# Two Strassen pairs of units, (20,21) and (26,27), in place of three in the second layer of a two-layer preactivation stack

**Trace summary.** The page is one execution under the profiler, slowest core; times in us unless marked ns, Lnnn a source line. Parts: engine busy times, 40 slices in busy tenths (PEclk is TensorE's granted clock), DMA queues, the critical chain, the costliest instruction groups (busy, mean ns, idle before and its releaser), DMA issues.

```text
span 368.8 us, 4499 instructions; the slowest of 8 cores (367.3 to 368.8 us)
## 1 busy us (share of the span) xinstructions
PE 347.2 (94%) x1527; PEld 287.0 (78%) x1527; DVE 320.5 (87%) x561; ACT 221.4 (60%) x343; POOL 83.4 (23%) x64
## 2 busy tenths in 40 slices
PE   0199999999999999999999999999999999999996
PEld 0077788888888888888888888888888888888885
DVE  1698899999999999998478879999999999699942
ACT  0759757773686555544535475786855776486532
POOL 0032705000007970005573323300030001300000
PEclk9999999999999999999999999999999999999999
DMA  8999997000000000000000004232063304530093
GB/s 200 327 325 290 333 304 245 30 0 0 3 0 1 2 0 3 0 1 0 2 0 0 2 0 146 85 137 93 2 225 116 116 0 151 193 115 0 2 329 126
DMA packets 19175, 35.95 MB, mean 97 GB/s; under 512 B 1616, under 2 KB 1872, under 8 KB 19152
## 3 DMA queue, kind: packets, MB, share of 16 engines
q1 hardware_dynamic: 19152, 35.66, 29.9%
HBM read 18.88 MB, written 16.78 MB: 97 GB/s over the span
## 4 chain that ended last, share of the span: by engine, by line
PE 89%; SPq 5%; DMA 4%; DVE 1%; issue 0%; ACT 0%
PE acc L530 29%; PE acc L531 29%; PE acc L532 29%; SPq L406 5%; DMA ring<-x 4%; SPq L412 1%; PE acc L545 0%; PE acc L544 0%; PE acc L543 0%; DVE input_stats L808 0%; DVE x_parts L959 0%; ACT acc L799 0%; DVE ring L1192 0%; DVE w_lo L876 0%; DVE centre L811 0%
## 5 line engine op out<-in xcount | busy, mean ns | idle before, releaser
L530 PE MATMUL acc<-x_parts,w_lo 128*128 128x512 f32 x436 | 169.8, 389 | 0.9 <-ACT early_sums L637 0.5
L531 PE MATMUL acc<-x_parts,w_hi 128*128 128x512 f32 x436 | 169.6, 389 | 0.0
L532 PE MATMUL acc<-x_parts,w_hi 128*128 128x512 f32 x436 | 169.6, 389 | 0.0
L583 ACT ACTIVATE x_parts<-ring,moments 128x512 fp32r<-128x512 f32 x95 | 65.6, 718 | 53.8 <-PE acc L532 39.0
L530 PEld LDWEIGHTS acc<-x_parts,w_lo 128*128 128x128 f32 x436 | 81.9, 188 | 18.7 <-issue 0.9
L959 DVE SCALAR_TENSOR_TENSOR x_parts<-ring,moments,x_parts 128x512 fp32r<-128x512 f32 x104 | 87.0, 868 | 9.6 <-ACT x_parts L583 7.7
L532 PEld LDWEIGHTS acc<-x_parts,w_hi 128*128 128x128 f32 x436 | 81.9, 188 | 17.0
L531 PEld LDWEIGHTS acc<-x_parts,w_hi 128*128 128x128 f32 x436 | 81.9, 188 | 16.8
L653 ACT ACTIVATE acc<-acc,bias 128x512 f32<-128x512 f32 x63 | 40.4, 656 | 15.4 <-PE acc L532 15.0
L966 DVE TENSOR_TENSOR ring<-ring,acc 128x512 f32<-128x512 f32 x63 | 40.6, 680 | 9.5 <-ACT acc L653 9.5
L816 DVE BATCH_NORM_STATS2 sum_stats<-ring 128x6 f32<-128x512 f32 x64 | 40.5, 677 | 4.0 <-POOL ring L448 4.0
(11 more groups left out here) (89 smaller groups left out, 314.8 us busy)
## 6 DMA issues: line engine op xcount, KB each, us to landing
ring<-x SPq DMA_DIRECT2D x64, 256.0 KB, 11.3
out<-ring SPq DMA_DIRECT2D x15, 1024.0 KB, 5.4
w_raw<-w SPq DMA_DIRECT2D x8, 256.0 KB, 10.3
out<-ring SPq DMA_DIRECT2D x3, 256.0 KB, 2.1
out<-ring SPq DMA_DIRECT2D x2, 128.0 KB, 2.0
bias<-b SPq DMA_DIRECT2D x1, 4.0 KB, 11.3
```

Source lines behind the costliest of these rows:

```text
L530: pe.matmul(bank, w_of(u, k, o, 1), x_hi(s), start=opens(u, k), stop=False)
L531: pe.matmul(bank, w_of(u, k, o, 0), x_lo(s), start=False, stop=False)
L532: pe.matmul(bank, w_of(u, k, o, 0), x_hi(s), start=False, stop=closes(u, k)).then_inc(steps_done, 1)
L583: act.activation(x_hi(slots[u, k]), ring[:, k, chunk_of(u)], ACT.Identity, bias=moments[:, k, 0, 0:1]).then_inc(hi_ready, 1)
```

**Old kernel.**

| What | Before |
|---|---|
| Time, median of 2 runs (lowest to highest) | 371.08 us (369.66 to 372.49) |
| Profiled execution, its own time | 370.6 us |
| Profiled execution, span of its slowest core (all cores) | 368.8 us (367.3 to 368.8) |
| TensorE matmul (PE) busy, instructions | 347.2 us (94%), 1527 |
| VectorE (DVE) busy, instructions | 320.5 us (87%), 561 |
| ScalarE (ACT) busy, instructions | 221.4 us (60%), 343 |
| GpSimd (POOL) busy, instructions | 83.4 us (23%), 64 |
| Chain that ended last | PE 89%, DMA queue 5%, DMA 4%, DVE 1% |

**Task.**

```python
def _gn(v, G=32, eps=1e-5):
    B_, H_, W_, C_ = v.shape
    g = v.reshape(B_, H_, W_, G, C_ // G)
    m = jnp.mean(g, axis=(1, 2, 4), keepdims=True)
    s = jnp.var(g, axis=(1, 2, 4), keepdims=True)
    return ((g - m) / jnp.sqrt(s + eps)).reshape(v.shape)

# x: (8, 64, 128, 512) f32, W: (512, 512) f32, b: (512,) f32
x = x + jnp.tanh(jnp.einsum('btsd,do->btso', _gn(x), L0_conv_W) + L0_conv_b)
x = x + jnp.tanh(jnp.einsum('btsd,do->btso', _gn(x), L1_conv_W) + L1_conv_b)
```

**Patch.** The list of first units of the pairs is the only line that differs. Pairs (24,25) and (28,29) go, a pair (26,27) comes, and (20,21) stays. Units 22 to 25 and 28 to 31 are then plain.

```diff
-SHARED = (20, 24, 28)
+SHARED = (20, 26)
```

**Estimate beforehand.** The prediction took TensorE to bound the second layer, with VectorE's and ScalarE's pair work hidden. Twelve more matmuls add 2.7 us: 371.1 + 2.7 = 373.8 us, 0.7% slower, range 372.0 to 375.8 us.

**After the run.** The kernel now needs 0.63% more time.

The kernel with two pairs takes 372.88 us (median of 23 runs) against 370.54 us before (median of 22): 1.0063 of it, 95% interval 1.0044 to 1.0083, so 1.6 to 3.1 us more. That is slower by a measurable amount and far inside 2%. In some executions of every kernel told of here some cores ran at a lower granted clock (four of the 23 after, at 393 to 425 us, and all four of the kernel with pairs at 20 and 24), and the ratios, spans and times of the experiments are told without those executions or cores.

What follows compares the result with a forecast made beforehand.

Steps and rivals of the forecast that it cites:

- TensorE alone bounds the second layer: Second layer: TensorE busy throughout, 0.9 us of waits after 20 us, so the pairs' VectorE and ScalarE work is hidden.
- The term of 12 matmuls at 0.227 us: TensorE's path to the end: one pair fewer adds 12 matmuls, 1527 to 1539, costing 2.7 us.
- a wider spacing of the pairs: Between the two pairs: their sums get more time to be made, so no new wait was expected.
- The part behind the last matmul: Kernel's end: expected to stay as it is, since the last units are plain in both kernels.
- The strongest way to the other side: Inside pairs: late operands space matmuls wider, 67 against 68 in 15 us; time near 372.4 us, possibly reading 371 us.
- The price of 1.3 us: Inside a pair: one matmul's room lost in each 15 us would eat about 1.3 us of a pair's gain.
- The work that VectorE loses: VectorE, off the path: about six splits and fourteen additions of 0.7 to 0.9 us fewer, some 15 us.
- The start: Time of the kernel before, to which the forecast added its term: 371.1 us.

**Why the prediction was right, and where it was off.**

The main cause is the number of matmuls. A pair computes two units with 84 matmuls and two plain units take 96, so one pair fewer puts 12 on an engine that is never idle in the second layer. At 0.227 us from start to start they cost 2.7 us, and from the first pair's third product to the last matmul (the stretch, below) TensorE took 119.7 us after the change and 117.0 us before. With the three pairs kept and 12 of their matmuls done twice it took the same 119.7 us; with two pairs and 12 matmuls left out it took 117.0 us again.

- That TensorE alone bounds the second layer was right. With the three pairs kept and 12 of their matmuls done twice, VectorE was busy for 17 us more than after the change, and the stretch was the same to 0.1 us. After 100 us no core shows a wait of TensorE, before or after.
- The term of 12 matmuls at 0.227 us, 2.7 us, was right. The time grew by 2.3 us (1.6 to 3.1), the stretch by 2.7 us. The difference of 0.4 us is within the interval; the first layer varies from core to core by more than that (the stretch began between 246.9 and 248.2 us on the eight cores before, and between 246.4 and 248.2 us after), so no cause in the change is needed for it. The median span of the cores at full granted clock went from 367.3 to 370.0 us, the full 2.7 us.
- That a wider spacing of the pairs changes nothing was right: with pairs at 20 and 24 in place of 20 and 26 the stretch was 119.7 us too. The part behind the last matmul stayed too, at 3.4 us against 3.6.
- The strongest way to the other side, that a pair's matmuls stand a little further apart than plain ones, was wrong, and so were its reading and its price. It read 67 matmuls against 68 in two windows of 15 us as a place lost in a pair. But such a count moves by one with the cut, and the window with 68, from 320 to 335 us, was mostly a pair too, as pair (28,29) begins at 324.4 us. Before the change the last 60 matmuls of pair (20,21) took 13.60 us and the 96 plain ones behind them 21.76 us, 0.2267 us each in both. The price of 1.3 us does not follow either: one matmul in each 15 us makes 1.3 matmuls over a pair's 19 us (84 x 0.227), which is 0.3 us, and would have put the time near 373.5 us and not 372.4. Twelve matmuls put into a pair cost the full 2.7 us.
- The work that VectorE loses was counted too low: six splits and fourteen additions of results were named, the six sums of data (`t2`, `t3`, `t4`) were forgotten. It lost 26 instructions and 16.5 us of busy time, not 20 and some 15. It lies off the path, so the time did not feel it.
- The start was off as well: the sum stood on 371.1 us, the median of two runs, where 22 runs gave 370.5. The predicted 373.8 us is 0.9 us above the measured 372.9, 0.6 of it from there.

**What to carry to other kernels.**

On a stage where one engine has no idle time, count its instructions and multiply by the distance between starts; the busy share and the shown duration of one instruction both hide the change. To check such a sum to 0.1 us, measure a stretch that begins behind the waits that vary, on every core, and not the span. To tell the count from everything that came with it, add the same number of instructions to the old kernel and take them from the new one.

**What the runs showed of the hardware.**

One of these matmuls, with 128x128 weights loaded for it alone (1539 loads for 1539 matmuls), costs 0.2267 us at 512 columns and 0.120 us at 256, from start to start at the full granted clock. The 256 columns between them cost 0.107 us, 0.417 ns each, which is one cycle at 2.4 GHz; what remains, 13 ns a matmul, is the same at these two sizes by this reckoning, and no other size was run. The price at 512 columns held with VectorE full, and with VectorE busy 37% of the time as in this stretch of the kernel after, which shows 90 matmuls in 20 us as a stretch with VectorE at 98% did before (280 to 300 us):

```profile
340.00:360.00 20.00, 20.00 (x90) 16.56 (x89) 7.41 (x11) 7.39 (x12) 0.00 (x0) 1.00 0.26 97
```

The Trainium skill, "TensorE: Matmul & The Clock Gate", section "Back-to-back issue gap", gives about 216 ns for an isolated matmul of 512 columns and about 131 ns as what a real stream of weight loads and matmuls sustains. Here the stream runs at 227 ns, so the measurement decides: the price is near the first figure, 11 ns above it, and far from the second.
